# Query, key and value projections as three fp32r products in a decoder layer on eight cores

## The chip, the cores and the metric

The kernel runs on all 8 NeuronCores of one Trainium2 chip, two dies of four cores each (cores 0 to 3 and 4 to 7). Each core computes two of the sixteen sequences, and no core waits for another. The metric is the device time in microseconds (us) of the slowest core. Engines are named as in the profile: PE (TensorE), DVE (VectorE), ACT (ScalarE), POOL (GpSimd) and SP (SyncE, which issues DMAs here).

## What is computed

A decoder layer: self-attention with a relative bias, then a cross-attention, then a mixture of experts. Only the first is touched by the change:

```python
def _L0_attn_ref(x, Wq, bq, Wk, bk, Wv, bv, rel_emb):   # x: layer-normed, (16, 512, 512), 16 heads of 32
    q = heads(x @ Wq + bq); k = heads(x @ Wk + bk); v = heads(x @ Wv + bv)
    scores = jnp.einsum('bhid,bhjd->bhij', q, k) / jnp.sqrt(jnp.float32(dk))
    attn = jax.nn.softmax(scores + bias[None], axis=-1)
    out = jnp.einsum('bhij,bhjd->bhid', attn, v)
```

## The kernel before

`self_attention` works on B = 2 sequences of L = 512 tokens. A chunk (index `cc` = 2c + b) is four heads of one sequence, so there are 8 chunks of 16 steps, a step being one head and 128 of its queries; `n` counts the 128 steps, `r` is a step's place in its chunk. Every engine runs an order that the Python loops write out.

**PE, before the loop**: 32 warm-up matmuls, `turn_tokens(0)` (16 transposes of the normed tokens of sequence 0), `project("q", 0)`, `project("k", 0)` and `turn_tokens(1)`. **PE, step n**: `scores(n + 2)` (one matmul, L315, of stacked high and low parts in fp32r), then the pieces of `pieces(n)`, then four transposes of probabilities (`turn_probs(n - 5)`, L325). A projection piece is one of four parts k of the contraction over 512: one fp32 matmul of 128x512 for q or k (`project`, L292, of a chunk's 128 features) or for v (`values`, L303, of 128 tokens by all 512 features). The trace holds two records for each fp32 matmul, so 32 matmuls stand there as 64. q and k take 4 pieces per chunk: k of the next chunk at r = 1, 2, 3, 5, q of the one after at r = 12 to 15, one piece a step; the pieces of chunk 1 are done two a step at n = 0 to 3. `V_PARTS` places the 32 value pieces: 16 of sequence 0 in steps 4 to 9 and 16 of sequence 1 in steps 10, 11, 22 and 23, two to four a step. Other pieces are `weigh_values` (L342, r = 8 to 11) and `turn_output` (L352).

**Two banks** of PSUM, `ps_m`, go round among tokens' transposes, projections, weighing and outputs: use i writes bank i % 2 and waits (`misc`) until use i - 2 has been read (`m_free`).

**ACT** copies each bank of transposed tokens to SBUF (`take_tokens`, L552), makes the fp32r high part of q and k (`high_part`, L562), takes the exponentials (L570) and half of the copies of turned probabilities (L434). **DVE** does the statistics and the norm of the tokens (L442, L450), the low part of q and k (`low_part`, L469), the bias and the maximum of each step (`add_bias`, L496), the values' bias (L479) and the other half of the copies (L434). **POOL** does little: the inverse deviations and the residual sum (L255).

**SP's queue** issues in this order: x of sequence 0, ident, the first columns of wq and wk, bq, bk, x of sequence 1, bv, the bias of head 0, then `stack_up(0)` (16 copies of the high and low parts from `split` to `stack`, L205, four a head), then wv, the biases of heads 1 to 4, and the rest. wq and wk have two buffers each (`WEIGHTS = 2`).

```python
            load_bias(0)
            stack_up(0)
            sp.dma_start(wv, chunked("wv")).then_inc(wv_loaded, 16)
            for h in range(1, BIASES):
                load_bias(h)
            load_weights(1)
```

## Time and profile before

| | |
|---|---|
| timed runs | 539.44 us median of 3 (538.93 to 560.2) |
| profiled execution, slowest core (core 2) | span 558.5 us |
| profiled execution, fastest core (core 7) | span 530.7 us |
| PE, DVE, ACT busy on core 2 | 486.5 (87%), 311.2 (56%), 310.9 us (56%) |
| POOL busy on core 2 | 77.9 us (14%) |
| self-attention | about the first 250 us |

A row of the timeline reads: start, duration, engine, line, operation, output <- inputs, shape, how many; in brackets the idle time of the engine before it and what ended that. PEld is PE's weight load. The records' ends on PE are modelled: a 128x512 matmul is shown longer than the distance to the start of the next, so distances between starts are what counts.

### The profile page before, as it was taken

Reading aid. Unit: us, or ns where it says so; the run is one execution under the profiler, and the core shown is the slowest. Engines: PE = TensorE matmul, PEld = TensorE weight load, DVE = VectorE, ACT = ScalarE, POOL = GpSimd, SP = SyncE. Lnnn points to the kernel's source line nnn. Section 1 sums busy time; section 2 is a strip of 40 time slices with the busy share of each in tenths; the row PEclk is TensorE's granted clock in tenths of the full one; section 3 lists DMA queues with packets and bytes.
Section 4 is the critical chain, followed back from the end, with each engine's and each line's share of the span. In section 5 each row is a group of like instructions: output and inputs, shape, how many; then the busy total and the mean of one; then the engine's idle time right before and its main releaser. Section 6 shows DMA issues by size and latency. Waiting matters only on the chain. (4 is left out here: it accounts for less than half of the span.)

```text
span 558.5 us, 8655 instructions; the slowest of 8 cores (530.7 to 558.5 us)
## 1 busy us (share of the span) xinstructions
PE 486.5 (87%) x2872; PEld 323.5 (58%) x2872; DVE 311.2 (56%) x680; ACT 310.9 (56%) x886; POOL 77.9 (14%) x78
## 2 busy tenths in 40 slices
PE   4876999999999999999885779888798599889955
PEld 3443556465556565677534457776676457789832
DVE  3422347457566667878646624555523754223996
ACT  1332327367675768697658856555522357768620
POOL 1100000000000000000115523334300531000000
PEclk8796888888888899999996999999899799999986
DMA  8078700652438325460015004000000840573813
GB/s 220 25 155 258 174 0 1 157 164 58 95 85 236 91 61 126 127 151 2 1 15 177 1 3 151 2 1 0 2 1 0 241 155 0 132 199 96 219 54 133
DMA packets 42842, 52.61 MB, mean 94 GB/s; under 512 B 5823, under 2 KB 25407, under 8 KB 42799
## 3 DMA queue, kind: packets, MB, share of 16 engines
q1 hardware_dynamic: 40495, 49.96, 33.8%
q10 hardware_dynamic: 2304, 2.10, 1.1%
q8 instruction: 24, 0.39, 0.3%
q14 instruction: 19, 0.16, 0.1%
HBM read 33.17 MB, written 2.10 MB: 63 GB/s over the span
## 5 line engine op out<-in xcount | busy, mean ns | idle before, releaser
L570 ACT ACTIVATE sa_prob<-sa_prob,sa_top 128x512 f32<-128x512 f32 x128 | 92.3, 722 | 73.6 <-DVE sa_top L496 72.5
L496 DVE CUSTOM_DVE_ANT_0 sa_prob<-sa_ps_s,sa_bias 128x512 f32<-128x512 f32 x128 | 86.0, 687 | 38.7 <-PE sa_ps_s L315 18.8
L325 PEld LDWEIGHTS sa_ps_t<-shared_ident,sa_prob 128*128 128x128 f32 x512 | 65.7, 149 | 65.7 <-issue 43.2
L325 PE MATMUL sa_ps_t<-shared_ident,sa_prob 128*128 128x128 f32 x512 | 84.9, 294 | 0.8 <-ACT shared_y L434 0.6
L315 PE MATMUL sa_ps_s<-sa_stack 128*128 128x512 f32 x128 | 67.0, 526 | 2.5 <-DMA sa_stack<-sa_split 2.5
L434 DVE COPY shared_y<-sa_ps_t 128x512 f32<-128x512 f32 x62 | 42.8, 690 | 42.6 <-PE sa_ps_t L325 42.1
L1014 ACT ACTIVATE ca_prob<-ca_ps_s,ca_ntop 128x120 f32<-128x120 f32 x128 | 44.5, 361 | 38.2 <-DVE ca_ntop L940 37.1
L867 PE MATMUL ca_ps_m<-ca_fc_split,ca_oT 128*128 128x512 f32 x192 | 48.6, 410 | 1.6 <-ACT shared_y L1000 1.6
L255 POOL TENSOR_TENSOR tokens<-tokens,sa_o 128x512 f32<-128x512 f32 x8 | 10.2, 1275 | 250.2 <-DVEq L513 250.2
L775 POOL TENSOR_TENSOR ca_prob<-ca_prob,ca_rtotal 128x480 f32<-128x480 f32 x32 | 35.3, 1107 | 67.1 <-DVE ca_rtotal L946 67.1
L867 PEld LDWEIGHTS ca_ps_m<-ca_fc_split,ca_oT 128*128 128x128 f32 x192 | 36.6, 194 | 11.8 <-ACT shared_y L1000 1.9
L1441 ACT ACTIVATE ff_inner<-ff_ps_f,shared_bias 32x32 f32<-32x32 f32 x128 | 35.9, 280 | 12.6 <-PE ff_ps_f L1260 11.2
L303 PE MATMUL sa_ps_m<-shared_y 128*128 128x512 f32 x64 | 37.0, 727 | 5.5 <-DMA shared_y<-in_wv 5.5
L1272 PE MATMUL ff_ps_d<-ff_f_ring,ff_inner 128*128 128x128 f32 (+1 forms) x192 | 35.5, 317 | 6.9 <-DMA ff_f_ring<-in_f 6.2
L434 ACT COPY shared_y<-sa_ps_t 128x512 f32<-128x512 f32 x66 | 37.4, 571 | 7.2 <-PE sa_ps_t L325 7.2
L292 PE MATMUL sa_ps_m<-shared_y,sa_wq 128*128 128x512 f32 x64 | 37.6, 687 | 0.8 <-ACT shared_y L552 0.8
L342 PE MATMUL sa_ps_m<-shared_y,cross_xn 128*32 128x512 f32 x256 | 36.6, 655 | 1.1 <-ACT shared_y L434 1.1
L953 DVE TENSOR_TENSOR ca_oT<-ca_ps_m,ca_oT 128x512 fp32r<-128x512 f32 x16 | 11.1, 692 | 46.6 <-ACT ca_oT L1026 46.6
L292 PE MATMUL sa_ps_m<-shared_y,sa_wk 128*128 128x512 f32 x64 | 36.0, 660 | 0.3 <-DVE sa_split L469 0.2
L1260 PEld LDWEIGHTS ff_ps_f<-ff_wide,shared_y 128*128 128x128 f32 x256 | 33.2, 192 | 2.7 <-DVE ff_wide L1307 1.2
L1380 DVE COPY shared_y<-ff_ps_d 128x256 f32<-128x256 f32 x32 | 13.6, 425 | 37.0 <-PE ff_ps_d L1272 37.0
L1260 PE MATMUL ff_ps_f<-ff_wide,shared_y 128*128 128x128 f32 x256 | 33.5, 275 | 0.8 <-ACT ff_wide L1307 0.8
(125 smaller groups left out, 724.8 us busy)
## 6 DMA issues: line engine op xcount, KB each, us to landing
sa_stack<-sa_split SPq DMA_DIRECT2D x128, 128.0 KB, 2.5
shared_y<-in_f SPq DMA_DIRECT2D x32, 256.0 KB, 5.5
ff_f_ring<-in_f SPq DMA_DIRECT2D x64, 128.0 KB, 3.5
sa_bias<-in_skewed SPq DMA_DIRECT2D x16, 448.0 KB, 6.3
ca_fc<-in_fc SPq DMA_DIRECT2D x1, 2048.0 KB, 9.3
out<-tokens ACTq DMA_DIRECT2D x16, 128.0 KB, 1.8
tokens<-in_x SPq DMA_DIRECT2D x4, 256.0 KB, 4.3
sa_wq<-in_wq SPq DMA_DIRECT2D x4, 256.0 KB, 4.9
```

The source lines that it names most:

```text
L292: mm = nc.tensor.matmul(ps_m[i % 2][:], wt[:, c % WEIGHTS, k, :], xnT[:, b, k, :], start=(k == 0), stop=(k == C - 1))
L303: mm = nc.tensor.matmul(ps_m[i % 2][:], xnT[:, b, k, t * P:(t + 1) * P], wv[:, k, :], start=(k == 0), stop=(k == C - 1))
L315: nc.tensor.matmul(ps_s[n % 3][:], stack[:, cc % 2, 0, a, t * P:(t + 1) * P], stack[:, cc % 2, 1, a, :], start=True, stop=True).then_inc(s ...
L325: tr = nc.tensor.transpose(ps_t[m % 3][:, t * P:(t + 1) * P], prob[:, h % PROBS, t, j * P:(j + 1) * P], ident[:])
L342: mm = nc.tensor.matmul(ps_m[i % 2][a * DK:(a + 1) * DK, :], v[:, b, j, f:f + DK], probT[:, (cc * G + a) % TURNED, j, :], start=(j == 0), ...
L434: copy(probT[:, h % TURNED, j, :], ps_t[m % 3][:]).then_inc(t_free[m % 3], 1)
L496: nc.vector.tensor_tensor_reduce(prob[:, hh % PROBS, t, :], ps_s[n % 3][:], bias[:, h % BIASES, off:off + L], -1.0, -LOWEST, ALU.add, ALU.min,
L570: nc.scalar.activation(tile, tile, ACT.Exp, bias=top[:, n % (2 * T):n % (2 * T) + 1], scale=-1.0, accum_out=total[:, cc, t, a:a + 1]).then ...
L867: mm = nc.tensor.matmul(bank[:], oT[:, u % 2, o_part, r, :], fc_split[:, fc_part, r, :], start=(r == 0 and i == 0), stop=(r == PAIRS - 1 a ...
L1014: op = nc.scalar.activation(prob[:, slot, a, :], ps_s[n % SCORE_BANKS][:, a * S:(a + 1) * S], ACT.Exp, bias=ntop[:, slot, a:a + 1], scale= ...
L1260: mm = nc.tensor.matmul(out[:, 0:P], f1_at(q)[:, k, :], taken[:, k, :, q, :], start=(k == 0), stop=(k == C - 1))
L1441: op = nc.scalar.activation(inner[mine, q, a * GROUPS:(a + 1) * GROUPS], ps_f[u % 3][mine, a * GROUPS:(a + 1) * GROUPS], ACT.Relu, bias=bi ...
```

## The change

Each projection becomes three matmuls in fp32r that add up in the same bank: high times high, then the two products of a high and a low part. x is split when its transposes leave PSUM: ACT writes the high part `xh`, DVE the low part `xl` (`low_tokens`), and only then is the bank free. The weights wq and wk are split chunk by chunk (`split_weights` on POOL, the first high parts on ACT) into `wqk`, with a single unsplit buffer `raw` instead of two each; wv is split once, the high parts on ACT, the low ones on POOL. wv is loaded ahead of bv and of the first bias. Two value tiles (`V_FIRST`) are projected before the loop, and `V_PARTS` packs the rest in steps 4 to 11, three or four pieces a step. ACT issues the stack's copies of heads 1 and 3 of chunk 0, SP those of heads 0 and 2. The statistics of sequence 1 stand between the first four `low_tokens` on DVE. The scratch for dynamic DMAs is given as 1024.

```diff
@@ self_attention @@
+TERMS = ((0, 0), (0, 1), (1, 0))
...
-    V_PARTS = ({4: (0, 2), 5: (2, 5), 6: (5, 8), 7: (8, 10), 8: (10, 13), 9: (13, 16)},
-               {10: (0, 4), 11: (4, 8), 22: (8, 12), 23: (12, 16)})
+    V_FIRST = ((0, 0), (0, 1))
+    V_PARTS = ({4: (8, 11), 5: (11, 14), 6: (14, 16)},
+               {7: (0, 3), 8: (3, 6), 9: (6, 9), 10: (9, 12), 11: (12, 16)})
...
@@ sync @@
-            sp.dma_start(bv[:], w["bv"].partition_broadcast(P)).then_inc(wv_loaded, 16)
+            sp.dma_start(wv, chunked("wv")).then_inc(wv_loaded, 16)
+            sp.dma_start(bv[:], w["bv"].partition_broadcast(P)).then_inc(bv_loaded, 16)
...
+                for a in range(0, G, 2 if cc == 0 else 1):
+                    stack_head(sp, cc, a)
...
             stack_up(0)
-            sp.dma_start(wv, chunked("wv")).then_inc(wv_loaded, 16)
@@ gpsimd @@
+            def split_weights(which, c):
+                kind = "qk"[which]
+                if c > 0:
+                    pool.wait_ge(m_full, use_of[kind, c * B - 1] + 1)
...
+                    nc.gpsimd.tensor_copy(wqk[:, which, 0], raw[:, which]).then_inc(w_high[which], 1)
+                pool.wait_ge(w_high[which], c + 1)
+                nc.gpsimd.tensor_tensor(wqk[:, which, 1], raw[:, which], wqk[:, which, 0].bitcast(F32),
+                                        ALU.subtract).then_inc(w_low[which], 1)
...
+            for k in range(C):
+                pool.wait_ge(wv_high, k + 1)
+                nc.gpsimd.tensor_tensor(wvs[:, 1, k], wv[:, k], wvs[:, 0, k].bitcast(F32), ALU.subtract
+                                        ).then_inc(wv_low, 1)
...
@@ tensor: project and, in the same manner, values @@
+                    pe.wait_ge(w_low[which], c + 1)
                 for k in ks:
-                    mm = nc.tensor.matmul(ps_m[i % 2][:], wt[:, c % WEIGHTS, k, :], xnT[:, b, k, :],
-                                          start=(k == 0), stop=(k == C - 1))
+                    if cc < B:
+                        freed(pe, use_of["x", b, k])
+                    for j, (w_part, x_part) in enumerate(TERMS):
+                        mm = nc.tensor.matmul(ps_m[i % 2][:], wqk[:, which, w_part, k, :], xs[b][x_part][:, k, :],
+                                              start=(k == 0 and j == 0), stop=(k == C - 1 and j == 2))
...
+            for b, t in V_FIRST:
+                values(b, t, range(C))
             for n in range(AHEAD):
                 scores(n)
@@ vector @@
+            def low_tokens(b, k):
+                i = use_of["x", b, k]
+                dve.wait_ge(x_high, b * C + k + 1)
+                nc.vector.tensor_tensor(xs[b][1][:, k, :], ps_m[i % 2][:], xs[b][0][:, k, :].bitcast(F32),
+                                        ALU.subtract).then_inc(m_free[i % 2], 1)
...
+            statistics(0, 0)
+            normalise(0, 0, xn)
+            for t in range(T):
+                low_tokens(0, t)
+                gather(1, t)
+            aggregate(1, 1)
+            normalise(1, 1, xn)
             low_part("q", 0)
             low_part("k", 0)
+            for k in range(C):
+                low_tokens(1, k)
@@ scalar @@
+            high_weights(0)
+            high_weights(1)
             take_tokens(0)
             high_part("q", 0)
+            high_value_weights(0)
+            high_value_weights(1)
+            act.wait_ge(bk_loaded, 16)
             high_part("k", 0)
+            high_value_weights(2)
+            high_value_weights(3)
             for b in range(1, B):
                 take_tokens(b)
+            act.wait_ge(low_ready, 2)
+            for a in range(1, G, 2):
+                stack_head(act, 0, a)
```

Three places of the order show what moves. The first is DVE's queue ahead of the loop; before, it reads as follows (`shared_y` holds the normed tokens, BN_STATS are the statistics of a token tile).

```order
L442 BN_STATS sa_stats<-tokens 128x6 x4
L445 BN_AGGR sa_mv<-sa_stats 128x2 x4
L450 TENSOR_SCALAR shared_y<-tokens,sa_mv,sa_rstd 128x512 x4
L469 SCALAR_TENSOR_TENSOR sa_split<-sa_ps_m,sa_bq,sa_split 128x512
L469 SCALAR_TENSOR_TENSOR sa_split<-sa_ps_m,sa_bk,sa_split 128x512
```

After the change the same stretch of DVE's queue is this; a `low_tokens` (L568) stands ahead of each statistics instruction.

```order
L568 TENSOR_TENSOR sa_xl<-sa_ps_m,sa_xh 128x512
L484 BN_STATS sa_stats<-tokens 128x6
L568 TENSOR_TENSOR sa_xl<-sa_ps_m,sa_xh 128x512
L484 BN_STATS sa_stats<-tokens 128x6
L568 TENSOR_TENSOR sa_xl<-sa_ps_m,sa_xh 128x512
L484 BN_STATS sa_stats<-tokens 128x6
L568 TENSOR_TENSOR sa_xl<-sa_ps_m,sa_xh 128x512
L484 BN_STATS sa_stats<-tokens 128x6
L494 BN_AGGR sa_mv<-sa_stats 128x2 x4
L499 TENSOR_SCALAR shared_y<-tokens,sa_mv,sa_rstd 128x512 x4
```

DVE now frees the banks of the transposed tokens, and it does so between instructions that wait for the load of sequence 1's x.

The second place is PE's queue at steps 21 to 24 of the kernel before, the end of chunk 1's k and the last eight value pieces.

```order
L292 MATMUL sa_ps_m<-shared_y,sa_wk 128x512
L325 MATMUL sa_ps_t<-shared_ident,sa_prob 128x128 x4
L315 MATMUL sa_ps_s<-sa_stack 128x512
L303 MATMUL sa_ps_m<-shared_y 128x512 x4
L325 MATMUL sa_ps_t<-shared_ident,sa_prob 128x128 x4
L315 MATMUL sa_ps_s<-sa_stack 128x512
L303 MATMUL sa_ps_m<-shared_y 128x512 x4
L325 MATMUL sa_ps_t<-shared_ident,sa_prob 128x128 x4
```

The third is the same stretch of PE's queue after the change, from the piece of step 21 on (L331 is `project`, L366 and L356 are transposes and scores, L383 is `weigh_values`).

```order
L331 MATMUL sa_ps_m<-sa_xh,sa_wqk 128x512
L331 MATMUL sa_ps_m<-sa_xl,sa_wqk 128x512
L331 MATMUL sa_ps_m<-sa_xh,sa_wqk 128x512
L366 MATMUL sa_ps_t<-shared_ident,sa_prob 128x128 x4
L356 MATMUL sa_ps_s<-sa_stack 128x512
L366 MATMUL sa_ps_t<-shared_ident,sa_prob 128x128 x4
L356 MATMUL sa_ps_s<-sa_stack 128x512
L366 MATMUL sa_ps_t<-shared_ident,sa_prob 128x128 x4
L356 MATMUL sa_ps_s<-sa_stack 128x512
L383 MATMUL sa_ps_m<-shared_y,cross_xn 32x512 x4
```

A single piece is three matmuls instead of one, and the value pieces are gone from steps 22 and 23.

## Rows read from the trace of the kernel before

**Rows 1.** Cores: span and mean granted clock

```profile
core 2: 558.5 us, clock 0.902
...
core 4: 558.4 us, clock 0.901
...
core 7: 530.7 us, clock 0.958
```

**Rows 2.** Busy time by stretch, core 7: PE, PEld, DVE, ACT, POOL; clock, DMA, GB/s

```profile
31.75:74.02 42.27, 38.79 (x120) 20.12 (x121) 18.49 (x44) 15.21 (x37) 0.00 (x0) 0.96 0.70 179
74.02:103.07 29.05, 29.05 (x147) 16.02 (x146) 18.54 (x44) 19.47 (x49) 0.00 (x0) 1.00 0.45 110
103.07:126.09 23.02, 22.92 (x135) 13.51 (x134) 17.80 (x44) 18.26 (x45) 1.28 (x1) 1.00 0.48 125
...
44.40:47.80 3.40, 3.40 (x6) 1.58 (x5) 1.42 (x5) 1.53 (x4) 0.00 (x0) 0.50 1.03 298
```

**Rows 3.** The same view of core 2, one stretch

```profile
60.00:200.00 140.00, 140.00 (x612) 78.19 (x611) 81.42 (x199) 82.57 (x196) 3.82 (x3) 0.81 0.43 105
```

**Rows 4.** Timeline, core 7: weight loads of fp32 projections in a row

```profile
22.55 0.19 PEld L292 LDWEIGHTS sa_ps_m<-shared_y,sa_wk 128*128 128x128 f32 x1 [0.24 <-issue]
22.98 0.19 PEld L292 LDWEIGHTS sa_ps_m<-shared_y,sa_wk 128*128 128x128 f32 x1 [0.24 <-issue]
```

**Rows 5.** Timeline, core 7, PE in the cross-attention: 24 fp32r products in a row

```profile
330.60 5.87 PE L867 MATMUL ca_ps_m<-ca_fc_split,ca_oT 128*128 128x512 f32 x24
336.30 0.60 PE L841 MATMUL ca_ps_t<-shared_ident,ca_prob 128*120 128x128 f32 x4
```

**Rows 6.** Timeline, core 7, PE: a step with one piece and one with none

```profile
101.55 0.48 PE L315 MATMUL sa_ps_s<-sa_stack 128*128 128x512 f32 x1
...
101.86 1.02 PE L292 MATMUL sa_ps_m<-shared_y,sa_wq 128*128 128x512 f32 x2
...
103.07 0.48 PE L315 MATMUL sa_ps_s<-sa_stack 128*128 128x512 f32 x1
...
112.19 0.48 PE L315 MATMUL sa_ps_s<-sa_stack 128*128 128x512 f32 x1
...
112.86 0.48 PE L315 MATMUL sa_ps_s<-sa_stack 128*128 128x512 f32 x1
```

**Rows 7.** Timeline, core 7, PE: a step with four value pieces

```profile
84.54 0.48 PE L315 MATMUL sa_ps_s<-sa_stack 128*128 128x512 f32 x1
84.85 3.60 PE L303 MATMUL sa_ps_m<-shared_y 128*128 128x512 f32 x8
...
88.64 0.48 PE L315 MATMUL sa_ps_s<-sa_stack 128*128 128x512 f32 x1
```

**Rows 8.** Timeline, core 7, ahead of the loop

```profile
13.34 0.59 ACT L552 COPY shared_y<-sa_ps_m 128x512 f32<-128x512 f32 x1 [1.32 <-PE sa_ps_m L272]
...
15.89 2.47 DVE L442 BATCH_NORM_STATS2 sa_stats<-tokens 128x6 f32<-128x512 f32 x4 [3.82 <-DMA tokens<-in_x]
...
16.72 5.56 PE L292 MATMUL sa_ps_m<-shared_y,sa_wq 128*128 128x512 f32 x8 [0.77 <-ACT shared_y L552]
...
22.12 3.60 PE L292 MATMUL sa_ps_m<-shared_y,sa_wk 128*128 128x512 f32 x8
...
27.31 10.19 SPq L205 DMA_DIRECT2D sa_stack<-sa_split  x16
...
31.75 0.96 PE L315 MATMUL sa_ps_s<-sa_stack 128*128 128x512 f32 x3 [2.48 <-DMA sa_stack<-sa_split]
```

**Rows 9.** Timeline, core 7, steps 2 to 4: the waits for wv and a bias

```profile
37.54 0.58 SPq L211 DMA_DIRECT2D shared_y<-in_wv  x1
...
43.99 3.33 PE L303 MATMUL sa_ps_m<-shared_y 128*128 128x512 f32 x4 [3.48 <-DMA shared_y<-in_wv]
...
45.54 0.69 DVE L496 CUSTOM_DVE_ANT_0 sa_prob<-sa_ps_s,sa_bias 128x512 f32<-128x512 f32 x1 [4.44 <-DMA sa_bias<-in_skewed]
```

**Rows 10.** The page's costliest groups: the POOL addition of 128x512

```profile
L255 POOL TENSOR_TENSOR tokens<-tokens,sa_o 128x512 f32<-128x512 f32 x8 | 10.2, 1275 | 250.2 <-DVEq L513 250.2
```

More of the change, by code:

```diff
@@ L55, in self_attention @@
     TAIL = QUERIES_AT - PER + PAIRS + 2
-    PROBS, TURNED, BIASES, WEIGHTS = 3, cross.turned.shape[1], 5, 2
+    PROBS, TURNED, BIASES = 3, cross.turned.shape[1], 5
     WARM_UP = 32
@@ L99, in self_attention @@
     turned = [[("x", b, k) for k in range(C)] for b in range(B)]
-    for use in turned[0] + [("q", 0), ("k", 0)] + sum(turned[1:], []):
+    for use in turned[0] + [("q", 0), ("k", 0)] + sum(turned[1:], []) + [("v", *bt) for bt in V_FIRST]:
         use_of[use] = len(use_of)
@@ L121, in self_attention @@
         veps, minus_half = sb("veps", [P, T]), sb("minus_half", [P, T])
-        xnT = cross.wide.rearrange("p (b c n) -> p b c n", b=B, c=C)
+        xh = nc.alloc_sbuf_tensor_at("sa_xh", [P, B, C, L], F32R, offset=cross.wide_at)
+        xl = [sb("xl", [P, C, L], F32R), nc.alloc_sbuf_tensor_at("sa_xl1", [P, C, L], F32R, offset=cross.xnT_at)]
+        xs = [(xh[:, b], xl[b][:]) for b in range(B)]
         v = cross.xn
@@ L167, in freed, with stack_head @@
             eng.wait_ge(m_free[i % 2], i // 2 + 1)
+        def stack_head(eng, cc, a):
+            for to, (first, step) in enumerate(STACK):
+                eng.dma_start(quadrants(stack, to)[:, cc % 2, :, a, :].bitcast(F32),
+                              quadrants(parts, a)[:, first:first + step + 1:step, :].bitcast(F32)
+                              ).then_inc(stacked[a], 16)
         @block.sync
@@ L202, in stack_up @@
                     sp.wait_ge(s_full, (cc - 1) * PER)
-                for a in range(G):
-                    for to, (first, step) in enumerate(STACK):
-                        sp.dma_start(quadrants(stack, to)[:, cc % 2, :, a, :].bitcast(F32),
-                                     quadrants(parts, a)[:, first:first + step + 1:step, :].bitcast(F32)
-                                     ).then_inc(stacked[a], 16)
+                for a in range(0, G, 2 if cc == 0 else 1):
+                    stack_head(sp, cc, a)
             load_bias(0)
             stack_up(0)
-            sp.dma_start(wv, chunked("wv")).then_inc(wv_loaded, 16)
             for h in range(1, BIASES):
@@ L300, in values @@
                     misc(i)
-                    pe.wait_ge(wv_loaded, 32)
+                    pe.wait_ge(wv_low, C)
                 for k in ks:
-                    mm = nc.tensor.matmul(ps_m[i % 2][:], xnT[:, b, k, t * P:(t + 1) * P], wv[:, k, :],
-                                          start=(k == 0), stop=(k == C - 1))
+                    for j, (x_part, w_part) in enumerate(TERMS):
+                        mm = nc.tensor.matmul(ps_m[i % 2][:], xs[b][x_part][:, k, t * P:(t + 1) * P],
+                                              wvs[:, w_part, k, :], start=(k == 0 and j == 0),
+                                              stop=(k == C - 1 and j == 2))
                 if ks[-1] == C - 1:
@@ L513, in scale_output @@
                 dve.sem_inc(o_scaled, 1)
-            for b in range(B):
-                statistics(b, b)
-                normalise(b, b, xn)
+            def low_tokens(b, k):
[10 more added lines that the diff above has]
+            normalise(1, 1, xn)
             low_part("q", 0)
             low_part("k", 0)
+            for k in range(C):
+                low_tokens(1, k)
+            for b, t in V_FIRST:
+                take_values(b, t)
             for n in range(STEPS + TAIL):
@@ L1479, in shared_spaces @@
     HEADS, HEAD = 6, T * L
+    experts, cross = Spaces(), Spaces()
+    y_at = next_address(nc)
     y = sb("y", [P, HEADS * HEAD + B * C * L])
@@ L1482, in shared_spaces @@
     wide = y[:, HEADS * HEAD:]
+    cross.turned_at = lambda head: y_at + 4 * head * HEAD
+    cross.wide_at = cross.turned_at(HEADS)
     queries = lambda first: turned[:, first:first + 2].rearrange("p h t n -> p (h t) n")
@@ L1486, in shared_spaces @@
     assert free == 2 and HEADS == 6
-    experts, cross = Spaces(), Spaces()
     experts.ident, experts.pick, experts.y = ident, pick, y
@@ L1508, in cross_space @@
     cross.xn = sb("xn", [P, B, L // P, D])
+    cross.xnT_at = next_address(nc)
     cross.xnT = [sb("xnT", [P, D // P, L]), cross.turned[:, 0]]
```

94 lines of the change are left out of this document (58 added, 36 removed).

## Prediction

> **What bounds the kernel now.** First the cores: the slowest of the profiled execution spans 558.5 us at a mean granted clock of 0.902, the fastest 530.7 us at 0.958 [rows 1]. The busy time by stretch says why: core 2 runs 60 to 200 us at clock 0.81, between the two levels of 1.2 and 2.4 GHz [rows 3], core 7 runs the same work at 1.00, the 2.4 GHz level [rows 2]. The longest timed run, 560.2 us, is 1.7 above the profiled span; I take that as what lies around it. The median of 539.4 us then stands for a slowest core of about 537.7, much nearer to core 7 than to core 2. So I make the sum on core 7's rows, and check it once on core 2.
>
> Next, the loop of self-attention, in stretches that begin and end with the scores of chunks' first steps (31.75, 74.02, 103.07, 126.09 us). In chunk 2 PE is busy 22.92 of 23.02 us, DVE 17.80, ACT 18.26 [rows 2]: PE sets the pace. The timeline shows it step by step: with one projection piece, 1.52 us from score to score (101.55 to 103.07); of this 0.31 to the piece, 0.86 the piece (two records, next paragraph), and the rest, 0.35, the transposes. With none it is 0.67 (112.19 to 112.86) [rows 6]; with four value pieces 4.10 (84.54 to 88.64) [rows 7].
>
> **The price of a piece.** An fp32 projection runs as two records, whose weight loads start 0.43 us apart [rows 4]: 0.86 us. The new products have their nearest row in the cross-attention: 24 fp32r matmuls of the same shape, also three products of high and low parts, take 336.30 - 330.60 = 5.70 us, 0.2375 each [rows 5]. Three make 0.71; a piece saves 0.15. The score before a piece is fp32r too, and then costs 0.24 instead of 0.31. So a step with one piece goes from 1.52 to 0.24 + 0.71 + 0.35 = 1.30: 0.22 saved. A bound from the other side is 0.31 a product, what a score costs ahead of an fp32 piece [rows 6]; then three cost 0.93 and nothing is saved. I take 0.24, since the row has the same mix of stationary and moving parts. The Trainium skill ("TensorE: Matmul & The Clock Gate", Back-to-back issue gap) gives an isolated N = 512 matmul about 216 ns at the full clock; by that estimate three cost 0.65 and the 80 pieces of the loop would save 5 us more. This trace disagrees by a tenth (0.2375 measured), and the sum goes by the row.
>
> **Ahead of the loop.** ACT reads the first bank at 13.34 for 0.59 us; DVE's subtraction follows (0.69 for a 128x512 read from PSUM, as the bias addition in [rows 9]). The second subtraction stands behind a statistics instruction that needs x of sequence 1, and that landed at 15.89; each statistics instruction takes 2.47 / 4 = 0.62 [rows 8]. So the subtractions end near 14.6, 17.2, 18.5 and 19.8, and q begins at 18.5, not 16.72. But q took 5.4 us, much of it at half clock (16.72 to 22.12), and now takes 12 x 0.24 = 2.9, some of it slow too: it ends near 22.4 and k near 25.3, against 22.12 + 3.60 = 25.7 less the modelled tail [rows 8]. The delay is thus paid for by cheaper products. POOL's two weight splits (1.28 each by the addition of the same size [rows 10]) start when ACT has made the high parts, near 12, and are done near 14.5: hidden by the wait for q's banks. If x landed 3 us later, q and all behind it would be 3 us later.
>
> After k, the four banks of sequence 1's tokens need 0.59 of ACT and 0.69 of DVE each, with two banks, behind k's low part (near 26.8): the last is free near 31. POOL's four splits of wv (5.1 us, from about 24) are done near 29, just in time; later than 30.5 they would be on the path. The two value tiles are 24 products, 5.7 us: 30.5 to 36.2. PE does little from 25 to 30.5, and after its 3.48 us wait for wv [rows 9] it was granted 0.50 for 3.40 us [rows 2]; one such stretch here costs half of it, 1.7. I take 37.5 for the first score, against 31.75 [rows 8]: **+5.8 us** (range +4.3 to +8). SP's copies of two heads (8 of the 16 that took 10.19 us [rows 8]) and ACT's of two, issued after its token copies near 30.5, have landed by 38: step 0 needs only head 0's, long there. Then the biases follow, 5 us sooner than behind 16 copies.
>
> **Chunk 0** (scores 0 to 16). Before: 42.27 us [rows 2], with the waits of PE for wv until 43.99 and of DVE for the bias of head 1 until 45.54 [rows 9]; both transfers are early now, so these waits go. After: 16 scores x 0.24, 34 pieces x 0.71 (8 of q and k, 24 values, 2 of q) and 9 sets of transposes x 0.35 make 3.8 + 24.2 + 3.2 = 31.2: **-11.1**. Two of its terms are moved work: 8 pieces done ahead of the loop and 8 taken in from chunk 1.
>
> **Chunk 1.** Eight single pieces save 8 x 0.22 = 1.8; eight value pieces leave steps 22 and 23, 2 x (4.10 - 0.67) = 6.9 [rows 6, 7]: **-8.6**. The run of light steps that this leaves is that of the later chunks, already in their 23.02 us.
>
> **Chunks 2 to 5** have eight single pieces each, chunk 6 has four: 36 x 0.22: **-7.9**. POOL splits the next weights several steps ahead of their use (2.6 us per matrix, during more than 8 us), so the single buffer costs nothing; were it late, PE's pieces and every score behind them would wait.
>
> **Waits that return.** With chunks of 21.3 us ACT is busy 86% and DVE 84%, up from 79% and 77%, and a step of 1.30 leaves less room for the path score, bias, exponential, transposes. I allow 0.3 us in each of six chunks: **+1.8**, with bounds 0 (PE still has the most work) and 5.8 (half of the single steps' 52 x 0.22 = 11.4 lost).
>
> Sum: 5.8 - 11.1 - 8.6 - 7.9 + 1.8 = **-20.0 us**, 539.4 to **519.4 us**. On core 2, at clock 0.81 until 200 us, the loop's terms up to there grow by 1 / 0.81: about 5.8 - 13.7 - 10.6 - 9.2 + 2 = -25.7, its profiled 558.5 + 1.7 would become 534.5. Cross-attention and experts stay as they are.
>
> **Rivals.** (1) The loop is held by latency, not by PE's work: half of the single steps' gain is lost, 5.7 less 1.8 allowed, about 523.5 us, and 525 with a late first score. For it: 14% idle time on ACT is not much. Against: PE busy 100% of chunk 1 even where steps are light [rows 2]. Chance 0.12.
>
> (2) The low clock comes back. If in most executions a core runs its self-attention at 0.81, as core 2 did for at least 140 us [rows 3], the time is core 2's, about 534.5, 1% under the median. For: denser fp32r products. Against: cores 6 and 7 never did so, and two of three timed runs are 20 us below. The skill (same page, Seeing it yourself) has a peak-current limiter at 13/16 of the clock for a whole die once three of its cores run dense matmuls; the share fits 0.81, but this execution speaks against a whole die: core 7 stood at 1.00 while core 4 of its die had core 2's span and mean clock [rows 1, 2]. Chance 0.07.
>
> (3) Slower. An fp32r product costs here what an fp32 record costs, 0.43, since each has its own weight load. A piece is then 1.29, 0.43 more than before; 80 pieces in the loop and 16 ahead of it add about 41 us, and with the stalls gone the time is about 570. It decides from 0.31 a product, where nothing is gained. Against: 24 products at 0.24 [rows 5]. Chance 0.02; other losses that end slower, 0.01.
>
> (4) The value move does nothing: wv or the bias of head 1 still comes late, and 5 of the 11.1 us stay: 524. Against: both are asked for long before. Chance 0.04.
>
> **Chances and range.** My forecast, 519.4 with its own range of 512 to 525, gets 0.74. About 539 +- 2% is what a measurement can tell from no change: faster by over 2% is all below 528.6. That holds for my case and rivals 1 and 4: 0.90; rival 2 lies within 2%: 0.07; slower has 0.03. The low end takes the terms at their best (first score at 36, no waits returning, a slowest core that still has some 0.81: -26); the high end takes in rival 1: 511 to 528.
>
> **What would show it.** Starts of the products 0.23 to 0.24 us apart; 1.30 us between scores in single steps; chunk 2 near 21.3 us; first score at 36 to 38.5 us; no wait on wv or a bias in steps 2 to 5; score 16 near 69. Wrong if PE waits for POOL's low parts, if DVE or ACT ends most of PE's waits in chunks 2 to 5, or if the granted clock is 0.5 through the value tiles.

## The result and the profile of the changed kernel

The changed kernel takes 532.3 us (median of four runs, 531.6 to 533.1) where the kernel before takes 538.9 to 539.4: ratio 0.9873, 95% interval 0.9848 to 0.9897. That is 7 us less; forecast were 20 less, and 532.3 lies above the range of 511 to 528. On another chip the changed kernel, run again, gave 531.9 and 0.9826 [0.9792, 0.9859]. The kernel before also has executions near 560 us, in several sessions nearly all of them, with most cores at the granted clock of 0.81 through self-attention as in [rows 3]; so below I compare lengths of chunks on cores that ran chunks 1 to 6 at 1.00. Chunk 0 does not have one clock everywhere: before, cores 6 and 7 spent 6 and 3 us of it at 0.50; in the changed kernel's repetition and in three more traces of that session (order only, statistics behind, the bias first) all eight cores spent 8 to 24 us around it at 0.81.

The view by core, against [rows 1]: no core is near 558 us now, and core 4 is the slowest.

```profile
core 3: 523.7 us, clock 0.954
core 4: 531.3 us, clock 0.939
core 5: 526.3 us, clock 0.942
```

Busy time by stretch, core 4, cut at the first scores of chunks 0 to 4, to be read against [rows 2] (columns: stretch, its length, then PE, PEld, DVE, ACT, POOL; clock, DMA share, GB/s):

```profile
39.93:72.59 32.66, 31.81 (x155) 25.46 (x154) 18.68 (x45) 14.72 (x35) 3.74 (x4) 1.00 0.61 155
72.59:93.69 21.10, 21.10 (x139) 14.48 (x138) 16.94 (x44) 18.85 (x50) 0.00 (x0) 1.00 0.33 75
93.69:118.57 24.88, 22.39 (x144) 14.87 (x142) 17.82 (x44) 18.25 (x45) 5.01 (x5) 1.00 0.77 183
118.57:140.94 22.37, 21.90 (x143) 14.90 (x142) 17.73 (x44) 17.73 (x44) 1.29 (x1) 1.00 0.42 95
60.00:200.00 140.00, 131.45 (x820) 92.15 (x820) 102.71 (x253) 102.15 (x250) 13.90 (x13) 1.00 0.52 124
```

Chunks 0 and 1 are 9.6 and 8.0 us shorter than on core 7 before. Chunk 2 is 1.9 us longer: PE is idle for 2.5 of its 24.9 us, where it was idle for 0.1 of 23.0 before. VectorE and ScalarE are no busier than before (17.8 and 18.3 us), and GpSimd, which has the splits now, is at 5.0; something is waited for.

The table gives means over the cores at clock 1.00 in chunks 1 to 6 (two cores of before, eight of each run of after, of which two had 3.4 us at 0.50 in the first trace), in us, beside the terms of the forecast, with the 0.3 of returning waits put to each of chunks 1 to 6:

| | before | after | after, again | change | forecast |
|---|---|---|---|---|---|
| first score | 32.4 | 38.6 | 37.4 | +6.2, +5.0 | +5.8 |
| chunk 0 | 43.3 | 33.6 | 34.4 | -9.7, -8.9 | -11.1 |
| chunk 1 | 29.05 | 21.10 | 21.10 | -8.0 | -8.3 |
| chunks 2 to 6 | 115.2 | 118.0 | 116.8 | +2.8, +1.6 | -6.4 |
| from chunk 7 to the end | 312.7 | 315.4 | 316.1 | +2.7, +3.4 | 0 |

The last line is scatter for the most part: the kernel before gave 314.8 in another execution, and over all eight cores it has 313.3 and 314.0, where kernels of this study that differ only in self-attention's loop have 313.9 to 317.2. A real part of 1 or 2 us is not excluded. The loss against the forecast stands in chunks 2 to 6: 8 to 9 us.

Two timelines of core 4 show it. First, a single step of PE (the score L356, three products L331, the transposes L366, the next score), which answers to [rows 6]:

```profile
93.69 0.48 PE L356 MATMUL sa_ps_s<-sa_stack 128*128 128x512 f32 x1
94.01 0.39 PE L331 MATMUL sa_ps_m<-sa_xh,sa_wqk 128*128 128x512 f32 x1
94.24 0.39 PE L331 MATMUL sa_ps_m<-sa_xl,sa_wqk 128*128 128x512 f32 x1
94.47 0.40 PE L331 MATMUL sa_ps_m<-sa_xh,sa_wqk 128*128 128x512 f32 x1
94.70 0.60 PE L366 MATMUL sa_ps_t<-shared_ident,sa_prob 128*128 128x128 f32 x4
95.05 0.48 PE L356 MATMUL sa_ps_s<-sa_stack 128*128 128x512 f32 x1
```

The products start 0.23 apart, but the score still keeps the engine 0.32 us: the step is 1.36, not 1.30. Second, the step with the first k piece (step 1 of chunk 4, chunk 4's first score being at 140.94), all engines:

```profile
145.61 0.69 ACT L626 ACTIVATE sa_split<-sa_ps_m,sa_bq 128x512 fp32r<-128x512 f32 x1 [1.69 <-DMA sa_stack<-sa_split]
146.33 0.75 DVE L518 SCALAR_TENSOR_TENSOR sa_split<-sa_ps_m,sa_bq,sa_split 128x512 fp32r<-128x512 f32 x1 [1.68 <-ACT sa_split L626]
...
147.13 0.50 PE L331 MATMUL sa_ps_m<-sa_xh,sa_wqk 128*128 128x512 f32 x1 [1.88 <-DVE sa_split L518]
```

ScalarE may not write q's high part of the next chunk into `split` before the 16 copies of this chunk's parts have left it; VectorE's low part and then PE's misc bank wait behind. The DMA queue of SP shows the copies (groups of 16 and 32 in a row, then weights and biases):

```profile
84.47 10.47 SPq L186 DMA_DIRECT2D sa_stack<-sa_split  x16
94.98 0.59 SPq L203 DMA_DIRECT2D sa_raw<-in_wq  x1
95.62 0.55 SPq L203 DMA_DIRECT2D sa_raw<-in_wk  x1
96.22 2.44 SPq L218 DMA_DIRECT2D sa_bias<-in_skewed  x4
```

And in the table of waits of 93 to 212 us (total, times, longest) the same chain stands, with the others that chunks 2 to 6 have:

```profile
PE sa_ps_m L331 <- DVE sa_split L518: 5.0, 5, 1.9
...
ACT sa_split L626 <- DMA sa_stack<-sa_split: 3.4, 3, 1.7
...
PE sa_ps_t L366 <- ACT shared_y L477: 2.9, 7, 0.9
DVE sa_prob L545 <- DMA sa_bias<-in_skewed: 2.1, 2, 1.5
```

### The profile page after: what moved, and what is told of

Read it like the earlier page. It is cut to its first block and busy times, and to the rows that moved or that the text cites. A ratio compares the mean times of both kernels' runs of the same rounds, so it can differ in the third digit from the quotient of the medians.

```text
span 531.3 us, 8883 instructions; the slowest of 8 cores (523.5 to 531.3 us)
## 1 busy us (share of the span) xinstructions
PE 455.8 (86%) x2968; PEld 336.0 (63%) x2968; DVE 315.9 (59%) x688; ACT 310.9 (59%) x892; POOL 97.0 (18%) x96
## 5 line engine op out<-in xcount | busy, mean ns | idle before, releaser
L545 DVE CUSTOM_DVE_ANT_0 sa_prob<-sa_ps_s,sa_bias 128x512 f32<-128x512 f32 x128 | 85.4, 687 | 19.8 <-PE sa_ps_s L356 10.8
L366 PEld LDWEIGHTS sa_ps_t<-shared_ident,sa_prob 128*128 128x128 f32 x512 | 59.9, 140 | 38.3 <-ACT sa_prob L634 27.8
L366 PE MATMUL sa_ps_t<-shared_ident,sa_prob 128*128 128x128 f32 x512 | 77.9, 276 | 3.7 <-ACT shared_y L477 3.6
L356 PE MATMUL sa_ps_s<-sa_stack 128*128 128x512 f32 x128 | 60.5, 475 | 0.9 <-DVE sa_top L545 0.9
L331 PE MATMUL sa_ps_m<-sa_xh,sa_wqk 128*128 128x512 f32 x128 | 50.4, 408 | 5.2 <-DVE sa_split L518 5.0
L953 PE MATMUL ca_ps_m<-ca_fc_split,ca_oT 128*128 128x512 f32 x192 | 49.7, 417 | 1.6 <-ACT shared_y L1086 1.6
L297 POOL TENSOR_TENSOR tokens<-tokens,sa_o 128x512 f32<-128x512 f32 x8 | 10.3, 1284 | 166.7 <-DVEq L562 166.7
L1039 DVE TENSOR_TENSOR ca_oT<-ca_ps_m,ca_oT 128x512 fp32r<-128x512 f32 x16 | 11.1, 692 | 46.6 <-ACT ca_oT L1112 46.6
L1346 PEld LDWEIGHTS ff_ps_f<-ff_wide,shared_y 128*128 128x128 f32 x256 | 34.3, 197 | 2.9 <-DVE ff_wide L1393 1.2
L383 PE MATMUL sa_ps_m<-shared_y,cross_xn 128*32 128x512 f32 x256 | 33.5, 603 | 1.1 <-ACT shared_y L477 1.1
L331 PEld LDWEIGHTS sa_ps_m<-sa_xh,sa_wqk 128*128 128x128 f32 x128 | 25.1, 196 | 11.0 <-DVE sa_split L518 6.6
L1474 DVE STREAM_TRANSPOSE ff_wide<-shared_y 128x512 f32<-128x512 f32 x32 | 31.0, 1040 | 0.1
```

Source lines behind the costliest of these rows:

```text
L331: mm = nc.tensor.matmul(ps_m[i % 2][:], wqk[:, which, w_part, k, :], xs[b][x_part][:, k, :], start=(k == 0 and j == 0), stop=(k == C - 1 a ...
L356: nc.tensor.matmul(ps_s[n % 3][:], stack[:, cc % 2, 0, a, t * P:(t + 1) * P], stack[:, cc % 2, 1, a, :], start=True, stop=True).then_inc(s ...
L366: tr = nc.tensor.transpose(ps_t[m % 3][:, t * P:(t + 1) * P], prob[:, h % PROBS, t, j * P:(j + 1) * P], ident[:])
L545: nc.vector.tensor_tensor_reduce(prob[:, hh % PROBS, t, :], ps_s[n % 3][:], bias[:, h % BIASES, off:off + L], -1.0, -LOWEST, ALU.add, ALU.min,
L953: mm = nc.tensor.matmul(bank[:], oT[:, u % 2, o_part, r, :], fc_split[:, fc_part, r, :], start=(r == 0 and i == 0), stop=(r == PAIRS - 1 a ...
L1346: mm = nc.tensor.matmul(out[:, 0:P], f1_at(q)[:, k, :], taken[:, k, :, q, :], start=(k == 0), stop=(k == C - 1))
```

## The experiments

Two theories from here on. **Stack**: the chain k pieces, k's low part, 16 copies of about 0.6 us each on one queue and their landing, q's high part, misc bank, first k piece paces chunks 2 to 6. **Pace of PE or latency**: PE's products, or the path from score to exponential to transposes, do. All lengths are means over the cores at clock 1.00 in chunks 1 to 6, chunk by chunk; what else the clock did is said at the run.

**The kernel before, unchanged**, for the spread of chunk lengths.

> The kernel before, unchanged, for a second trace. In the first trace core 7 ran its loop at a granted clock of 1.00, chunks 2 to 5 took 23.0 to 23.4 us each, and after the scores of chunk 7's first step came 313 us. Theory S (the copies of split to stack, with their reuse of one split buffer, pace the loop) and theory P (PE's work paces it) both expect the same again, now on all cores at a clock of 1.00: first score near 32 us, chunk 0 near 42 to 44, chunk 1 29.05, chunks 2 to 5 near 23.2, then 313 us; slowest core near 537.

Measured: chunks 43.6, 29.05, 23.0, 23.3, 23.2, 23.0, 22.1; all within 0.3 us of the first execution. These are cores 6 and 7; the other six were at 0.81, and the time was 563.0 us and not near 537.

**Two buffers for q's parts.** (The other lines of this edit address the copies and make room.)

```diff
-        split = sb("split", [P, 2, 2, L], F32R)
+        split = sb("split", [P, 3, 2, L], F32R)
+        half_of = lambda which, cc: 2 if which else cc % 2
-                        act.wait_ge(stacked[a], PER_STACK * cc)
-                nc.scalar.activation(split[:, which, 0], ...
+                        act.wait_ge(stacked[a], PER_STACK * (cc - 1 + which))
+                nc.scalar.activation(split[:, half_of(which, cc), 0], ...
```

> The changed kernel with two buffers, taken in turn, for the high and low parts of q, so that ACT's high part of the next q no longer waits for the 16 copies of the chunk before. Theory S: that wait (with PE's bank behind it) is what holds chunks 2 to 6 at 22.3 to 25.9 us and step 4 of chunk 0 at 3 to 5.3 us. It goes; single steps stay 1.36; chunks 2 to 6 fall to 21.6 to 22.5, chunk 0 to 30 to 31.5; together 9 to 12 us less: 520 to 524 us. Theory P: no more than 2 us less. Theory L (PE waits for DVE or ACT because they are nearly full): less than 3 us, and the gaps at the first k piece stay.

Measured: chunks 2 to 6 of 23.4, 22.3, 23.5, 22.3, 21.8 against 23.9, 22.5, 24.3, 23.2, 23.0 in the changed kernel's repetition; step 1 takes 1.73 us instead of 1.9 to 3.0. Chunk 7's first score comes 5.1 us earlier, where 9 to 12 were expected: the even chunks missed their band, and chunk 0 took 33.0 and not 30 to 31.5 (its step 4 fell from 4.1 to 2.3, its step 5 rose from 3.3 to 4.4). The profiled time is 538.5 us (527.8 to 550.7 in five executions): cores 4 and 5 ran self-attention at the clock of 0.81, cores 2 and 3 the stretch from 371 us on (last section). The chunk lengths are of the six cores that ran the loop at 1.00.

**One product instead of three** (high by high only; two thirds of the projections' work are left out, and the result is less exact).

```diff
-TERMS = ((0, 0), (0, 1), (1, 0))
+TERMS = ((0, 0),)
```

> The changed kernel with the first product alone (high times high), so the two products with low parts are left out of q, k and v; all splits, copies and waits stay. 192 products of 0.23 us are gone from PE, 8 x 2 x 0.23 = 3.7 us per full chunk. Theory S: chunks 3 and 5 keep at least 20.5 us (the path k pieces, low part, 16 copies, landing, high part is shortened only by k's own pieces), so they lose 2 us or less; chunk 1, which has slack, loses all 3.7. Theory P: chunks 2 to 5 lose 3.7 or more each, to under 19.5 us.

Measured: 526.1 us; single steps of 0.90 us, yet chunks 2 to 6 of 23.9, 22.2, 23.9, 23.5, 24.2. Step 1 took 3.1 to 5.1 us: what the products gave up, the wait for the stack took. PE's work does not pace these chunks. The clock fell to 0.50 for 3.4 us at a time in some of them (means of 0.93 to 0.99 in chunks 2 to 6), but chunk 3 ran at 0.99 and gained 0.2 us. Chunk 1, at 1.00 throughout, lost only 0.3 us (20.8), against 3.7 expected: there is little to gain in it either, for another reason. No copy is waited for in it; its step 7, without a piece, went from 0.77 to 1.22 and its steps 2 and 3 from 1.36 to 1.8, and PE waits there for ScalarE and VectorE. So this run clears PE, but does not by itself tell the stack from latency; the run with two queues does.

```profile
91.30 0.50 PE L331 MATMUL sa_ps_m<-sa_xh,sa_wqk 128*128 128x512 f32 x1 [2.13 <-DVE sa_split L518]
```

**The same two buffers in the kernel before.**

> The kernel before (fp32 projections, old order) with the same two buffers for q's parts. Theory S: here the copies were only just late (PE's extra 0.37 us at the first k piece, 1.90 instead of 1.53), so 0.4 us in each of chunks 2 to 6 and something in chunk 0, where wv and a bias are awaited anyway: 1 to 3 us less than before, 536 to 538 us. Theory P: no change at all.

Measured: ratio 0.9979 [0.9924, 1.0034], no change, as the theory of PE's pace had it; the 1 to 3 us of the stack theory did not come. All cores of its trace ran at 0.81 in self-attention, where chunks 2 to 4 take 27.09 us as in the kernel before at that clock: a step of PE is longer there and the copies have time. It bounds nothing at 1.00.

**The changed kernel again**, on a second chip, for the comparisons below.

> The changed kernel, unchanged, on the chip of the other runs of this call. By its first trace: first score 35.5 to 40.1 us, chunk 1 21.1, chunks 2 to 5 22.3 to 25.9, chunk 6 23.0. Where a granted clock of 1.00 holds through the loop the slowest core is near 531; where it is 0.81, chunks of 23.8 lose little of their waits and the kernel is near 543 against 560 for the kernel before.

Measured: 531.9 us and the lengths of the table above.

**The change's order with the old fp32 projections.**

```diff
-    V_PARTS = ({4: (0, 2), 5: (2, 5), 6: (5, 8), 7: (8, 10), 8: (10, 13), 9: (13, 16)},
-               {10: (0, 4), 11: (4, 8), 22: (8, 12), 23: (12, 16)})
+    V_FIRST = ((0, 0), (0, 1))
+    V_PARTS = ({4: (8, 11), 5: (11, 14), 6: (14, 16)},
+               {7: (0, 3), 8: (3, 6), 9: (6, 9), 10: (9, 12), 11: (12, 16)})
...
+            sp.dma_start(wv, chunked("wv")).then_inc(wv_loaded, 16)
             sp.dma_start(bv[:], w["bv"].partition_broadcast(P)).then_inc(wv_loaded, 16)
```

> The kernel before with the change's order alone: wv loaded ahead of bv, two value tiles before the loop, the new placing of the values, ACT issuing the copies of heads 1 and 3 of chunk 0; the projections stay fp32 with one bank reader. On cores at clock 1.00: first score 31.8 + 8 pieces of 0.86 less the part that fits in the wait for the copies (2.5 us) = near 37; chunk 0 near 16 x 0.23 + 34 x 0.86 + 9 x 0.35 = 36 to 39 instead of 42 to 45; chunk 1 22.2 instead of 29.05. Theory S: chunks 2 to 6 stay at their floor, 23.0 to 23.5, although the cover in steps 22 and 23 is gone, because fp32 pieces are longer; the move is worth 6 to 9 us. Theory P expects the same here; the rival that the move itself makes the later chunks long would show chunks 2 to 5 of 24 or more.

Measured: 535.9 us (one run). First score 35.1, chunks 40.5, 22.2, 24.3, 23.4, 23.7, 23.0, 22.1; the first score of chunk 7 at 214.3, against 219.9 before and 209.6 with the whole change. Of the 10.3 us won up to there, the order gives 5.6 and the products 4.7. The order's part may be understated, as this run spent 15 to 24 us of chunk 0 (40.5, where 36 to 39 were expected) at 0.81 and the repetition 10 to 15. Chunk 2 is 1.3 us longer than before: without the value pieces of steps 22 and 23 its copies have less cover. Chunks 2 to 6 take 116.5 us here and 116.8 with the cheap products: in them the products gained nothing, net of about 1 us for the scaling that the whole change moves (below).

**Statistics of sequence 1 behind all subtractions.**

```diff
             for t in range(T):
                 low_tokens(0, t)
-                gather(1, t)
+            for t in range(T):
+                gather(1, t)
```

> The changed kernel with the four statistics of sequence 1 behind all four low parts of sequence 0 on DVE, not between them. My reading of the start: low parts 2 to 4 end at 17.2, 18.5 and 19.8 because the statistics wait for x; without them q begins 1 to 2 us sooner, while the norm of sequence 1 comes later by about the same. If q and k set the first score it comes 1 to 2 us sooner (near 37); if the norm and the banks of sequence 1 set it, it does not move or comes later.

Measured: 533.7 us, first score at 39.1, not earlier. On core 4 the subtractions end at 18.7 us instead of 20.3, but the normalisation of sequence 1 begins at 22.9, as before the edit (22.8), and the value tiles hang on that one.

**Value tiles in steps 4 to 6 instead of ahead of the loop.**

```diff
-    V_FIRST = ((0, 0), (0, 1))
-    V_PARTS = ({4: (8, 11), 5: (11, 14), 6: (14, 16)},
+    V_FIRST = ()
+    V_PARTS = ({4: (0, 6), 5: (6, 11), 6: (11, 16)},
```

> The changed kernel with one edit: the two value tiles that are projected ahead of the first score go into steps 4 to 6 with the rest (steps 4, 5, 6 take 6, 5, 5 value pieces). It prices the start. In the changed kernel's trace the 24 value products stand between 32.3 and 39.9 us on core 4, the first score follows at 39.9, and the first four copies to the stack were issued by about 30.8. Theory 'the values are the start': the first score falls from a mean of 37.4 (36.2 to 38.8 by core) to 33 to 34, chunk 0 grows by 24 products x .23 = 5.5 us (34.4 to 40) or by less where its step 4 (3 to 5 us of waiting) hides some of them: start and chunk 0 together -1 to +1.6 us, and the whole 531 to 534. Rival 'the start is held by the copies' landing whatever PE does': the first score stays above 36, chunk 0 grows by the same, and the whole is 535 or more.

Measured: 537.5 us. The first score came 6.1 us earlier, at 31.3; but chunk 0 grew by 13.3, more than twice the 5.5 that the 24 products were to cost. On core 4:

```profile
42.91 0.69 ACT L626 ACTIVATE sa_split<-sa_ps_m,sa_bq 128x512 fp32r<-128x512 f32 x1 [5.50 <-DMA sa_stack<-sa_split]
...
44.43 1.22 PE L343 MATMUL sa_ps_m<-sa_wvs,sa_xh 128*128 128x512 f32 x2 [3.95 <-DVE sa_split L518]
```

The value pieces queue for the bank behind q of chunk 1, whose high part waits for chunk 0's copies. Ahead of the loop the same pieces fill the time in which these copies run. Not all of the growth is that queue: step 4 took 7.5 us longer, step 6 2.6 and the first four distances between scores together 2.8, and after the wait PE ran the packed pieces at half clock, which these runs do not separate from the wait. Core 4, from 43.30 us:

```profile
43.30:50.20 6.90, 5.77 (x14) 4.53 (x15) 3.52 (x8) 4.42 (x11) 3.19 (x4) 0.51 0.56 126
```

So the two early value tiles are worth 7.2 us up to chunk 1's first score (6.7 against the first trace), and the expectation (-1 to +1.6) was wrong. Moved work must be priced with what it stands behind.

**First of the next biases ahead of the copies**, with two buffers for q; the next weights go behind the biases.

```diff
+                for h in hs[:1]:
+                    load_bias(h)
                 if cc + 1 < CHUNKS:
                     stack_up(cc + 1)
+                for h in hs[1:]:
+                    load_bias(h)
```

> q with two buffers, and on SP's queue the first of the four biases of the next heads ahead of the 16 copies, the other three before the weights. Theory S (SP's queue is the place where things are late): the even chunks' wait at step 7 goes (1.62 to 1.12), so chunks 2 and 4 fall from 22.78 (cores at clock 1.00) to 22.25 like the odd ones; chunks 3 and 5 stay 22.25, since there PE waits for the exponentials; 1 us less than with two buffers alone. Rival: the bias was not what was late; chunks 2 and 4 stay at 22.8.

Measured: 527.8 us (525.3 to 531.1), ratio 0.977 [0.9717, 0.9824] to before; the changed kernel has 0.9826 [0.9792, 0.9859] in the same session, and the two intervals overlap. The wait for the bias in steps 4 and 5 went (1.0 and 1.6 us to 0.67 and 1.36). But chunks 2 and 4 (24.0, 23.1) did not fall to chunk 3's 22.3: their step 7 took 2.4 and 2.0 us where it takes 1.1 in chunk 3 and 1.7 without this edit. A late bias was not the cause of that.

**Two queues for the copies.** From chunk 1 on GpSimd issues the copies of heads 2 and 3, and splits the weights behind them.

```diff
+            sem_of = stacked if a < G // 2 or cc == 0 else by_pool
-                for a in range(0, G, 2 if cc == 0 else 1):
+                for a in range(0, G, 2) if cc == 0 else range(G // 2):
                     stack_head(sp, cc, a)
...
+                    pool.wait_ge(low_ready, 2 * (cc + 4))
+                    for a in range(G // 2, G):
+                        stack_head(pool, cc + 3, a)
```

> The changed kernel with one edit: from chunk 1 on GpSimd issues the copies of heads 2 and 3 to the stack, and SyncE only those of heads 0 and 1 (8 each instead of 16 on one queue); GpSimd splits the weights of the next column right after its copies instead of before them. Theory 'the 16 copies of .6 us on one queue, with their landing, pace the chunks of the loop': with 8 copies SyncE is done 4.7 us earlier, the step with the first k piece (1.9 to 4.2 us now) falls to 1.4 to 1.9, and chunks 2 to 6 fall from 22.5 to 24.3 to 21.7 to 22.6, if GpSimd needs about .6 us a copy too: whole 526 to 529. If GpSimd needs 1.2 us or more for each, its 8 take as long as the 16 did and nothing moves. Rival 'the latency of score, bias, exponential and transposes paces those chunks': they stay at 22.5 to 24.3 and the whole at 532.

Measured: 526.4 us (one run); chunks 2 to 6 of 22.8, 22.3, 22.8, 22.3, 22.4; the even two are 0.2 above the band expected. Step 1 fell to 1.73 (2.4 in chunk 6), and steps 4 and 5 of the even chunks, which waited for a bias issued behind the copies, to 0.67 and 1.36. The two queues, core 4, chunk 2:

```profile
107.60 7.42 SPq L195 DMA_DIRECT2D sa_stack<-sa_split  x8
```

```profile
107.86 4.29 POOL L195 DMA_DIRECT2D sa_stack<-sa_split  x8 [18.47 <-DVEq L539]
```

SP now needs 0.93 us for each of its eight, not 0.65, so the group is done in 7.4 us instead of 10.5: 30% less, not half. That was enough. The edit touches nothing of PE's work or of the path from score to exponential, so the stack theory stands, and the others fall for this part.

**Both: two queues and two buffers for q.**

> The same edit on top of the fastest kernel so far (two buffers for q's parts, first bias ahead of the copies: 527.8, chunks 2 to 6 of 24.0, 22.3, 23.1, 22.3, 21.7). Its first k piece waits only some .4 us, so the theory of the copies gives at most .4 us a chunk here: whole 526 to 528. If the copies of the even chunks (23.1 to 24.0) were late for another reason that a second queue mends (scores waiting for the stack behind weights and biases), up to 1.5 us more. Rival, latency: no change, 527.8. If GpSimd's copies are slower than SyncE's, the scores of heads 2 and 3 wait and the loop gets longer.

Measured: chunks 2 to 6 of 22.8, 22.3, 22.8, 22.3, 21.7, and 524.4 us for the profiled run (another 525.6; three more 539.5 to 565.6, with mean clocks of 0.79 to 0.90 on cores 6 and 7 or on 4 to 7). Of these only chunk 6 gains over two queues alone, so the odd chunks' 22.26 is no longer the stack's; the copies were late for no other reason.

**Two queues, timed.**

> The kernel of the run before the last, unchanged, timed in three rounds: does the gain of two queues stand beyond one run? Theory of the copies: 525 to 528 where the kernel before takes 539 to 542, a ratio of .971 to .977, with chunks 2 to 6 of 22.3 to 22.8 us again, against .9826 [.9792, .9859] for the changed kernel. If the single run was a lucky one: 530 to 533 and a ratio that meets that of the changed kernel. A denser TensorE may also bring back the clock of .81 in some runs, as with two buffers for q: those would take 540 or more.

Measured: the same chunk lengths, 525.9 us for the profiled run, 526.8 and 527.4 in two more. The other three took 536.6 to 537.8, with mean clocks near 0.90 on cores 0 and 1, 4 and 5, or 4 to 7: such times were expected at 540 or more. The ratio, 0.9363 [0.9306, 0.942], is to a kernel before of 560 us in that session, though the same chip gave 541 in an earlier one; 525.9 / 539 is 0.976, within what was expected.

**Scaling of the query weights at step 8 instead of step 4**, once with two queues and once in the changed kernel.

```diff
-    ... (12, 13, 14, 15), 4
+    ... (12, 13, 14, 15), 8
```

What it undoes is seen in the trace with two queues, core 4, in step 7 of chunk 2:

```profile
103.64 0.63 ACT L667 ACTIVATE sa_raw<-sa_raw 128x512 f32<-128x512 f32 x1
...
106.29 0.63 PE L383 MATMUL sa_ps_t<-shared_ident,sa_prob 128*128 128x128 f32 x4 [0.76 <-ACT shared_y L494]
```

> The kernel with two queues for the copies, with one more edit: ScalarE scales the next query weights at step 8 instead of step 4 of chunks 0, 2 and 4 (step 10 in the kernel before). Theory 'the .63 us of scaling delay the exponentials that step 7's transposes wait for': step 7 of chunks 2 and 4 falls from 1.62 to 1.1 us, these chunks from 22.78 to 22.3, the rest stays, and the whole loses about 1 us (525 to 526 where it was 526). Rival 'the even chunks are held by something of theirs else, bias or weights': 22.78 stays. If GpSimd's split of the weights, which waits for the scaling, is late now, steps 12 to 15 of chunks 0, 2 and 4 get longer than 1.36 us.

Measured: step 7 of chunks 2 and 4 falls from 1.62 to 1.11 and the chunks from 22.78 to 22.27; the odd chunks stay, and so do steps 12 to 15 at 1.36: GpSimd's split of the weights is still in time. 524.6 us in the profiled run and in one more, as with two queues and two buffers (524.4); two others took 538.8 and 539.4, with a pair of cores at mean clocks of 0.88 to 0.90. The theory holds to the tenth.

> The changed kernel with that edit alone (scaling at step 8 instead of step 4). Theory as above, on top of the wait for the copies, which stays: step 7 of chunks 2 and 4 falls from 1.73 to some 1.1 to 1.2, the chunks from 23.9 and 24.3 to 23.3 and 23.7 and the whole by about 1 us, 531. If the two waits overlap (a step 1 that is late for the copies gives ScalarE time to catch up), less: no change.

Measured: 528.5 us (one run); step 7 falls from 1.71 and 1.68 to 1.20 and 1.09, chunk 2 from 23.9 to 23.3. In chunk 4 step 1 took 3.4 instead of 2.9 us, which gives back what step 7 gained. Of the 3.4 us less than the other run of the changed kernel 1.7 are there by chunk 7's first score; the rest is scatter.

## Why the prediction was wrong, point by point

- **What bounds the kernel.** "PE sets the pace" was read from PE's 22.92 busy of 23.02 us in [rows 2], and 36 single steps of PE were priced at their full saving. That hid a second chain that was just as long. This is the step that failed. A busy share says which engine is last, not by how much. The kernel before shows the chain once one asks when ScalarE may write q's next high part. In chunk 2 it had room: on core 7 SP had issued the 16 copies by 97.3 us, and ScalarE started at 105.97 without waiting for them.

```profile
86.69 10.57 SPq L205 DMA_DIRECT2D sa_stack<-sa_split  x16
...
105.97 0.69 ACT L562 ACTIVATE sa_split<-sa_ps_m,sa_bq 128x512 fp32r<-128x512 f32 x1
...
107.81 0.30 PEld L292 LDWEIGHTS sa_ps_m<-shared_y,sa_wk 128*128 128x128 f32 x2 [0.41 <-DVE sa_split L469]
```

  In chunk 3 it had none: ScalarE waited for the copies on core 7 (0.28 us) and on core 6, where step 1 took 2.8 us. In chunks 4 to 6 of both cores the last copy landed 0.1 to 0.3 us before ScalarE started. Core 6:

```profile
133.46 0.69 ACT L562 ACTIVATE sa_split<-sa_ps_m,sa_bq 128x512 fp32r<-128x512 f32 x1 [1.15 <-DMA sa_stack<-sa_split]
```

  The long step 1 alone is no sign of it. It took 1.90 us before even in chunk 2, where the other single steps took 1.53, and the same 0.37 stays with two queues and two buffers (1.73 against 1.36), where ScalarE waits for no copy. It is the turn of the bank, from q's last piece through ScalarE and VectorE to k's first; that kernel, core 4:

```profile
95.66 0.19 PEld L351 LDWEIGHTS sa_ps_m<-sa_xh,sa_wqk 128*128 128x128 f32 x1 [0.42 <-DVE sa_split L538]
```

- **Its own sign.** "Wrong if DVE or ACT ends most of PE's waits in chunks 2 to 5": so it came; on core 4 they end all of PE's waits from 93 to 212 us.
- **The price of a piece.** Products of 0.23, not 0.24: right. The step's 1.30 was mis-sized: the 0.31 ahead of a piece was put to the fp32 piece, but stays 0.32 ahead of an fp32r one. A step saves 0.17, not 0.22: some 1.6 us in chunks 2 to 6 and 0.4 in chunk 1. The Trainium skill ("TensorE: Matmul & The Clock Gate", Back-to-back issue gap) gives an isolated matmul of this size 216 ns at the full clock; measured are 230 here, between that and the 237.5 of the forecast's row.
- **Ahead of the loop.** Right in size (+5.0 to +6.2 for +5.8) and near in its parts: on core 4 the subtractions ended at 20.3 us instead of 19.8, and the value tiles began at 32.3 instead of 30.5, when their bank came free, and ran first at half clock:

```profile
32.33:36.30 3.97, 3.97 (x9) 3.13 (x10) 0.69 (x1) 0.07 (x1) 0.00 (x0) 0.50 0.75 192
36.30:39.93 3.63, 3.63 (x17) 2.94 (x16) 0.69 (x1) 0.00 (x0) 0.00 (x0) 0.96 1.05 225
```

- **Chunk 0.** The waits for wv and for head 1's bias of [rows 9] are gone, as forecast. The 31.2 us had PE never waiting; but in step 4 q of chunk 1 waits for the copies of chunk 0, 3.9 to 4.1 us where 2.4 were summed (5.3 on core 0). That is the stack chain again, here on core 0:

```profile
44.09 0.69 ACT L626 ACTIVATE sa_split<-sa_ps_m,sa_bq 128x512 fp32r<-128x512 f32 x1 [4.74 <-DMA sa_stack<-sa_split]
```

- **Chunk 1.** -8.0 for -8.3: right in size, with 1.4 from the single steps where 1.8 was counted.
- **Chunks 2 to 6.** -6.4 was forecast, +1.6 came in the repetition; the 8.0 between them, by steps: step 1 rose from 10.0 us in all five chunks to 12.6, where 8.9 was forecast (3.7); the other single steps (1.6); steps 4 and 5 of the even chunks, which wait for a bias behind the copies (1.0); steps 7 and 8, which wait for ScalarE, 3.5 us longer where 1.5 was allowed (2.0). Against these stands 0.4: the forecast counted four single pieces in chunk 6, and there are six. (Its "52" single steps, used only for the bound on returning waits, are 46 in chunks 1 to 6.) The first and third parts are shown by two queues, which takes both away but for 0.6 us of chunk 6's step 1. Of the 3.5 us, 1.1 is the scaling, which the change moved from step 10 to step 4; the forecast did not price that move, and the run with step 8 shows it. The other 2.4, above all step 7 at 1.11 instead of 0.67 in every chunk, I read as ScalarE having 0.17 us less per step; that is not shown, as no run took it apart.
- **"The single buffer costs nothing"** was said of the weights, and for them it holds: PE never waits for GpSimd's parts in these chunks. The single buffer that cost was `split`, which the change does not touch.
- **The rivals.** Latency (1) is likely true for 2 to 3.5 of the 8 us, by the last part above. The low clock (2) came only for 10 to 15 us of chunk 0, in one of the two traces of this kernel, and start and chunk 0 together agree within 0.5 us in the two. The product at 0.43 (3) is refuted by 0.23. That the value move does nothing (4) is refuted by the waits for wv and a bias that are gone, and twice more: by 5.6 us for the order alone and by the 7 us of the values put back.
- None of the cases had the mechanism that decided: a chain of transfers beside PE, as long as PE's own work, so that taking work from PE returned as waiting. It accounts for the first and third parts, 4.7 of the 8 us, and for 1.5 to 1.7 us of chunk 0.

## What to carry to other kernels

Before pricing work off the engine that is 99% busy, take each buffer that its steps depend on and follow it to the end: engines, copies, queue. Note by how much the last transfer landed before it was needed (here 0.1 to 0.3 us); the gain ends where the two chains meet. A step that is longer than its like is a place to start and not yet the proof: compare it in a kernel without the suspected wait. Here the chain was a row of DMA issues, and a second queue for it was worth 4.3 us in chunks 2 to 6, where the cheaper arithmetic, with the scaling that moved beside it, was worth nothing. And an instruction that the diff only moves, even one of 0.6 us, has to be looked up in the row where it lands.
